# Making a later block's first keys and queries between the units of the block before it

## The edit

The keys of the wide attention (all samples) and sample 0's norm, turn, four query groups and their stores to DRAM leave the start of `block_wide` and are made in `block_self`, in places between the units of its last sample (units k = 0 to 15 of sample 3). They use buffers that are free by then: sample 0's slot of the values for the query parts, one buffer each of the stacks for the key parts. `block_wide` then begins with reads from DRAM, the values, and sample 1's norm; its ring `Q` of two more PSUM banks is gone. The diff, cut to its core:

```diff
@@ block_self @@
+        wide = Moments(b, "wide", 0)
+        wide_key_units, wide_query_units = (10, 12, 13, 14), (4, 5, 8, 9)
+        wide_keys = [a[:, 1, :, :]... for a in (qs, ks)]
+        wide_query = lambda m, part: vv[:, 0, 2 * (m % 2) + part, :].bitcast(F32R)
...
     # tensor
+            def wide_turn():
+                pe.wait_ge(s_wn, 1)
+                bank = b.R.fill(pe, "wide_turn")
+                for i in range(NT):
+                    mm = pe.transpose(bank[:, i * P:(i + 1) * P], xn[:, i, :], core.K("ident"))
+                mm.then_inc(b.R.full, 1)
+            def wide_project(m):
+                b.R.done(pe, "wide_turn")
+                bank = b.R.fill(pe, ("wide_q", m))
+                cut = m * P, m * P + P
+                three(bank, (core.W("a2q", 0, *cut), core.W("a2q", 1, *cut)), (nl, nh)).then_inc(b.R.full, 1)
+            def wide_key(m):
+                bank = b.R.fill(pe, ("wide_k", m))
+                pe.matmul(bank[:, 0:PAIR * NKE], core.X("a2k", m * P, m * P + P), wide_ctx, start=True, stop=True)\
+                    .then_inc(b.R.full, 1)
             def side(u, k):
+                if u + 1 == PAIR:
+                    if k == 2:
+                        wide_turn()
+                    if k in wide_query_units:
+                        wide_project(wide_query_units.index(k))
+                    if k in wide_key_units:
+                        wide_key(wide_key_units.index(k))
...
     # scalar: wide_hi (k == 2), the high part of each query and key (same units)
     # gpsimd: wide.gpsimd(g, 0) at k == 1
     # vector: wide_lo (k == 3), the low parts one unit later, and
+                if u + 1 == PAIR and k == 0:
+                    v.wait_ge(s_w0, 1)
+                    wide.vector(v, 0, x1(0))
+                if u + 1 == PAIR and k == 1:
+                    wide.apply(v, 0, xn, x1(0)).then_inc(s_wn, 1)
...
     # sync
+            for m in range(4):
+                b.R.done(sp, ("wide_q", m))
+                for part in range(2):
+                    sp.dma_start(core.qkd[0, 0, m, part], f32(wide_query(m, part))).then_inc(s_wq[m % 2], 16)
+            b.R.done(sp, ("wide_k", 3))
+            for part in range(2):
+                sp.dma_start(core.kw[part]..., f32(wide_keys[part])...).then_inc(s_wk, 16)
+            for parity in range(2):
+                sp.wait_ge(s_wq[parity], 64)
+            sp.wait_ge(s_wk, 32)
@@ block_wide @@
     # tensor
-            for m in range(4):
-                keys(m)
-            turn(0)
-            project(0)
-            project(1)
-            project_values(0)
-            project(2)
-            project_values(1)
-            project(3)
+            for u in range(PAIR):
+                project_values(u)
             turn(1)
-            project_values(2)
-            project_values(3)
             for piece in pieces(0):
                 scores(piece)
...
     # scalar
-            for m in range(4):
-                keys(m)
             ones(0)
-            hi(0)
-            for n in range(4):
-                project(n)
             hi(1)
...
     # vector
-            stats(0)
-            keys(0) ... keys(3), apply(0), lo(0), project(0) ... project(3)
             stats(1)
             project_values(0)
             apply(1)
+            for u in range(1, PAIR):
+                project_values(u)
             lo(1)
...
     # sync
-            b.A.done(sp, ("k", 3))
-            for us in (first, others):
-                for part in range(2):
-                    write_keys(part, us)
             read_keys(first)
-            write(0)
-            write(1)
             read(0)
-            write(2)
             read(1)
-            write(3)
             read(2)
             read_keys(others)
             read(3)
```

More of the change, by code:

```diff
@@ L1674, in block_self, with wide_query_free @@
         s_nw = b.sem("newton")
+        wide = Moments(b, "wide", 0)
+        s_w0 = b.sem("wide_first")
+        s_wn = b.sem("wide_norm")
+        s_whi = b.sem("wide_norm_hi")
+        s_wkhi = b.sem("wide_key_hi")
+        s_wphi = b.sem("wide_proj_hi")
+        s_wq = [b.sem(f"wide_q_out{i}") for i in range(2)]
+        s_wk = b.sem("wide_k_out")
+        wide_key_units, wide_query_units = (10, 12, 13, 14), (4, 5, 8, 9)
+        wide_ctx = core.ctxn.rearrange("c u n -> c (u n)")
+        wide_keys = [a[:, 1, :, :].rearrange("p q t -> p (q t)")[:, 0:4 * PAIR * NKE]
+                     .rearrange("p (u m n) -> p u m n", u=PAIR, m=4) for a in (qs, ks)]
+        wide_query = lambda m, part: vv[:, 0, 2 * (m % 2) + part, :].bitcast(F32R)
+        def wide_query_free(eng, m):
+            if m >= 2:
+                eng.wait_ge(s_wq[m % 2], 32)
+            else:
+                b.O.read(eng, ("o", 4 * (PAIR - 2) + 3))
         x = lambda u: core.toks(core.x, u)
@@ L1962, in gelus, with wide_hi, wide_project, wide_key @@
                     a.activation(hidden(u)[:, m, :], bank, ACT.Gelu, bias=core.bias[:, 8 + m:9 + m]).then_inc(b.A.free, 1)
-            def side(u, k):
+            def wide_hi():
+                bank = b.R.read(a, "wide_turn")
+                a.activation(nh, bank, ACT.Copy).then_inc(s_whi, 1)
+            def wide_project(m):
+                bank = b.R.read(a, ("wide_q", m))
+                wide_query_free(a, m)
+                a.activation(wide_query(m, 0), bank, ACT.Identity, bias=core.bias[:, 12 + m:13 + m]).then_inc(s_wphi, 1)
+            def wide_key(m):
+                bank = b.R.read(a, ("wide_k", m))
+                b.A.read(a, ("st", 4 * (STEPS - 3) + 3, 3))
+                a.activation(wide_keys[0][:, :, m, :], bank[:, 0:PAIR * NKE].rearrange("p (u n) -> p u n", u=PAIR),
+                             ACT.Identity, bias=core.bias[:, 20 + m:21 + m]).then_inc(s_wkhi, 1)
+            def side(u, k):
+                if u + 1 == PAIR:
+                    if k == 2:
+                        wide_hi()
+                    if k in wide_query_units:
+                        wide_project(wide_query_units.index(k))
+                    if k in wide_key_units:
+                        wide_key(wide_key_units.index(k))
                 if k == 2 and u + 1 < PAIR:
@@ L2030, in powers @@
                     norm.gpsimd(g, u + 1)
+                if k == 1 and u + 1 == PAIR:
+                    wide.gpsimd(g, 0)
                 if u:
@@ L2058, in _ @@
             tail.gpsimd(g, PAIR - 1)
+            g.wait_ge(s_tn, PAIR)
             rest(PAIR - 1)
@@ L2131, in last_stats, with wide_lo, wide_project, wide_key @@
                 last.vector(v, u, x1(u))
-            def mid(u, k):
+            def wide_lo():
+                bank = b.R.read(v, "wide_turn")
+                v.wait_ge(s_whi, 1)
+                v.tensor_tensor(nl, bank, f32(nh), ALU.subtract).then_inc(b.R.free, 1)
+            def wide_project(m):
+                bank = b.R.read(v, ("wide_q", m))
+                v.wait_ge(s_wphi, m + 1)
+                wide_query_free(v, m)
+                v.scalar_tensor_tensor(wide_query(m, 1), bank, core.bias[:, 12 + m:13 + m], f32(wide_query(m, 0)),
+                                       ALU.add, ALU.subtract).then_inc(b.R.free, 1)
+            def wide_key(m):
+                bank = b.R.read(v, ("wide_k", m))
+                v.wait_ge(s_wkhi, m + 1)
+                v.scalar_tensor_tensor(wide_keys[1][:, :, m, :], bank[:, 0:PAIR * NKE].rearrange("p (u n) -> p u n", u=PAIR),
+                                       core.bias[:, 20 + m:21 + m], f32(wide_keys[0][:, :, m, :]), ALU.add, ALU.subtract)\
+                    .then_inc(b.R.free, 1)
+            def mid(u, k):
+                if u + 1 == PAIR:
+                    if k == 3:
+                        wide_lo()
+                    if k - 1 in wide_query_units:
+                        wide_project(wide_query_units.index(k - 1))
+                    if k - 1 in wide_key_units:
+                        wide_key(wide_key_units.index(k - 1))
                 if k % 4 in (1, 2) and (k < 4 or u + 1 < PAIR):
@@ L2166, in side @@
                     if k == 13:
-                        last.gains(v, ch, u - 1, x1(u - 1), x1(u - 1), "ln2")
+                        ins = last.gains(v, ch, u - 1, x1(u - 1), x1(u - 1), "ln2")
+                        if u == 1:
+                            ins.then_inc(s_w0, 1)
             for kind in range(2):
@@ L2227, in _ @@
                 read(n)
+            for m in range(4):
[4 more added lines that the diff above has]
+            for part in range(2):
+                sp.dma_start(core.kw[part].rearrange("q d u m n -> (q d) (u m n)"),
+                             f32(wide_keys[part]).rearrange("p u m n -> p (u m n)")).then_inc(s_wk, 16)
+            for parity in range(2):
+                sp.wait_ge(s_wq[parity], 64)
+            sp.wait_ge(s_wk, 32)
     core.mem_a.close()
@@ L2253, in block_wide @@
         th, tl = core.nh4[:, 2, :], core.nl4[:, 2, :]
-        norm = Moments(b, "norm", 0)
```

(48 more changed lines are left out.)

## What the kernel has to compute

```python
def _mha(x, y, wq, wk, wv, ...):
    xn = _ln(x, lnx_g, lnx_b)
    yn = _ln(y, lny_g, lny_b)
    q = einsum('bsc,hcd->bhsd', xn, wq)
    k = einsum('btc,hcd->bhtd', yn, wk)
    v = einsum('btc,hcd->bhtd', yn, wv)
    a = softmax(einsum('bhsd,bhtd->bhst', q, k) * D ** (-0.5))
    o = einsum('bhst,bhtd->bhsd', a, v)          # causal mask for a1 only
    x_out = x + o @ li1_w + li1_b
    h = gelu(_ln(x_out, ln3_g, ln3_b) @ li2_w + li2_b)
    return x_out + h @ li3_w + li3_b
# a1: y = x, and ln2 behind it; a2: y = the context, x = ln2's result
```

## Baseline

| | |
|---|---|
| median of 3 runs | 1334.37 us (1332.77 to 1336.53) |
| the profiled execution's own time | 1336.31 us |
| its span in the trace | 1334.7 us |
| mean granted TensorE clock | 0.898 |
| TensorE busy | 1130.2 us, 85% |
| VectorE busy | 850.5 us, 64% |
| ScalarE busy | 668.5 us, 50% |
| GpSimd busy | 343.1 us, 26% |

### Profiler output for the unedited kernel

How to read it: one execution, slowest core, us unless ns; L and a number is a source line. 1 busy time by engine, 2 the same in 40 slices (tenths; PEclk the granted TensorE clock), 3 DMA queues, 4 the chain that set the end, 5 groups by cost and what they waited for, 6 DMA issues and landing times. The chain is left out here.

```text
span 1334.7 us, 19218 instructions
## 1 busy us (share of the span) xinstructions
PE 1130.2 (85%) x6788; PEld 730.8 (55%) x6788; DVE 850.5 (64%) x2248; ACT 668.5 (50%) x1056; POOL 343.1 (26%) x340
## 2 busy tenths in 40 slices
PE   5988899997999999999985698986599977896885
PEld 3445788784444554554434365654477755583434
DVE  6754889997868748747622556434566665757654
ACT  3655645553566656557661378763323211423661
POOL 4211200000244434434540325343200010004122
PEclk9998999997799999999996679989799966895996
DMA  6221000015345343344200676410100000002101
GB/s 171 90 56 54 16 1 1 5 60 135 100 129 141 97 111 111 107 103 123 48 1 0 200 188 176 126 41 1 53 1 1 1 16 15 0 1 62 26 23 32
DMA packets 53038, 87.58 MB, mean 66 GB/s; under 512 B 10071, under 2 KB 16351, under 8 KB 52559
## 3 DMA queue, kind: packets, MB, share of 16 engines
q1 hardware_dynamic: 51423, 85.67, 23.6%
q10 hardware_dynamic: 1520, 0.68, 0.2%
HBM read 51.59 MB, written 27.49 MB: 59 GB/s over the span
## 5 line engine op out<-in xcount | busy, mean ns | idle before, releaser
L2099 DVE TENSOR_REDUCE s_score_max<-banks 128x1 f32<-128x512 f32 x256 | 166.3, 685 | 83.1 <-PE banks L1749 82.6
L1943 ACT ACTIVATE s_weights<-banks 128x512 f32<-128x512 f32 x256 | 140.3, 595 | 98.7 <-PE banks L1767 98.1
L2051 POOL TENSOR_TENSOR s_masked<-s_weights,consts 128x512 f32<-128x512 f32 x64 | 82.1, 1283 | 178.2 <-ACT s_weights L1943 178.2
L1767 PE MATMUL banks<-s_q_stack,s_k_stack 104*128 104x512 f32 x256 | 114.2, 452 | 13.1 <-ACT s_q_stack L1934 8.0
L1749 PE MATMUL banks<-s_k_stack,s_q_stack 96*128 96x512 f32 x256 | 112.7, 451 | 13.0 <-DVE s_score_max L2099 9.0
L401 POOL TENSOR_TENSOR rstd<-var_eps,consts 128x4 f32<-128x4 f32 x28 | 29.6, 1056 | 321.1 <-DVE var_eps L393 320.9
L1767 PEld LDWEIGHTS banks<-s_q_stack,s_k_stack 104*128 104x128 f32 x256 | 48.9, 193 | 85.8 <-ACT s_weights L1943 62.8
L1611 POOL TENSOR_TENSOR rstd<-var_eps,consts 128x4 f32<-128x4 f32 x24 | 24.4, 1017 | 261.5 <-DVE var_eps L1603 137.4
L1352 ACT ACTIVATE e_gate_silu<-e_gate_clipped 128x512 f32<-128x512 f32 x64 | 40.4, 631 | 75.0 <-DVE e_gate_clipped L1427 75.0
L1749 PEld LDWEIGHTS banks<-s_k_stack,s_q_stack 96*128 96x128 f32 x256 | 51.7, 203 | 38.9 <-DVE s_score_max L2099 25.9
L1259 PE MATMUL banks<-e_w,e_hidden 128*128 128x128 f32 x512 | 68.8, 278 | 4.5 <-DVE e_hidden L1438 4.5
(11 more groups left out here) (434 smaller groups left out, 2913.5 us busy)
## 6 DMA issues: line engine op xcount, KB each, us to landing
s_q_stack<-qk_scratch SPq DMA_DIRECT2D x48, 256.0 KB, 4.0
s_k_stack<-qk_scratch SPq DMA_DIRECT2D x48, 256.0 KB, 6.1
w_q_stack<-qk_scratch SPq DMA_DIRECT2D x48, 256.0 KB, 4.2
qk_scratch<-w_q_parts SPq DMA_DIRECT2D x32, 256.0 KB, 2.4
qk_scratch<-normT_hi SPq DMA_DIRECT2D x26, 256.0 KB, 2.0
qk_scratch<-normT_lo SPq DMA_DIRECT2D x26, 256.0 KB, 2.3
L0x_q_stack<-L0x_q_parts SPq DMA_DIRECT2D x48, 64.0 KB, 2.0
L3x_q_stack<-L3x_q_parts SPq DMA_DIRECT2D x48, 64.0 KB, 2.0
```

Of the source, the lines that this page charges most:

```text
L1767: pe.matmul(bank, ks[0:STKM, n % 3, lane, kt * P:kt * P + P], qs[0:STKM, n % 3, lane, :], start=True, stop=True).then_inc(b.A.full, 1)
L1943: a.activation(weights(i)[:, lane, :], bank, ACT.Exp, scale=scale).then_inc(b.A.free, 1)
L2051: g.tensor_tensor(pm[:, i % 2, :, :], weights(i)[:, :, kt * P:(kt + 1) * P], core.K("mask").unsqueeze(1).to_broadcast([P, 4, P]), ALU.mult ...
L2099: v.tensor_reduce(mx[:, n % 2, t, lane:lane + 1], bank, AX, ALU.max).then_inc(b.D.free, 1)
```

## Timing with the edit

Run time went down by 0.8%.

| | before | after |
|---|---|---|
| median | 1332.87 us (20 runs) | 1324.99 us (20 runs) |
| lowest to highest | 1327.93 to 1343.18 | 1314.04 to 1342.35 |
| ratio to before | | 0.992, 95% interval 0.9903 to 0.9937 |
| span of the profiled execution | 1334.7 us | 1319.3 us |
| mean granted clock in it | 0.898 | 0.900 |

The ratio stands for 10.6 us less (8.4 to 12.9 us by its interval and 1332.87 us). The medians of all runs are 7.9 us apart, and the means 9.1 us, or 10.1 us without the one slow run, of 1342.35 us, which the ratio leaves out. TensorE's busy time is the same to 1.4 us.

The account below looks back on a forecast made before the run. The prediction took a serial chain to bound the wide block's start, and TensorE the first half of the self attention's last sample. 1334.4 - 15.5 + 6 = 1325 us, between 1319.5 and 1331.

Parts of the forecast that it names:

- The mechanism: Wide block's start: a serial chain (keys, norm, turn, projection, store, read back); the change takes out all but the reads.
- main term: Start of the wide block: the first exponent matmul comes 15.5 us earlier.
- the price: Self attention's last sample: the moved work adds 6 us.
- 15.5 us gained at the start: Wide block: first exponent matmul near 754.5 us instead of 770.2 us; 8.6 us from first scores to it stay.
- The sum of issue and landing times of transfers: Wide block's start: six reads issued in about 3.3 us, the last landing 4 to 6 us later, near 746 us.
- added matmul time: Self attention's last sample: four projections, the turn and eight key matmuls make 7 to 10 us, less where they overlap.
- 4 us for the queries: Last sample's first half, TensorE busy 47.1 of 49 us: the queries cost about 4 us.
- 2 us for the keys: Last sample's second half, 12.4 us of 48 free on TensorE: the keys cost perhaps 2 us.
- output tail up to the barrier: End of the self attention block: claimed to be unchanged.
- The forecast's way to a slower kernel: Last sample: nine items sharing one PSUM bank hold TensorE, 1.5 us or more each; 20 us longer, 1339 us; slower 0.05.
- the forecast's two terms: 15.5 us gained at the wide block's start and 6 us added in the self attention's last sample.

## Review

### Why the prediction was right, and where its steps were not

The kernel was forecast at 1325 us with 9.4 us less than before; measured were 1324.99 us and, by the ratio, 10.6 us less (8.4 to 12.9), with the medians 7.9 us apart. The mechanism was right, and its main term held; the price and several smaller terms did not, and that the total is so close is partly luck. The main cause of this outcome is that the wide attention no longer begins with a serial chain. Behind the barrier between the two blocks, the first scores had to wait for norm, turn, projection, store and read back, 23.3 us in all, and the first exponent matmul came 31.9 us behind the block's start. With the chain's work done earlier, only reads, values and the next sample's norm are left, and these marks stand at 8.2 and 16.9 us: 14.9 us gained. Leaving the queries' part of the chain in place, with only the keys moved, gave the first scores at 20.6 us and a time of 1330.25 us; moving the queries' part alone gave 14.2 us and 1326.23 us (the kernel before had 1333.66 us in that session). So most of the gain is the queries' chain, and the keys count once it is gone.

Point by point:

- The forecast said 15.5 us gained at the start, with first scores 7.7 us and the first exponent matmul 16.2 us behind the block's start. Measured: 14.9 us, 8.2 us and 16.9 us. This step held, and it repeats: the last mark was 31.9 and 31.6 us in two traces with the old start, and 16.9 us in two with the new one. The sum of issue and landing times of transfers, taken from the old trace, was good to half a microsecond for the first ones.
- The forecast put the added matmul time at 7 to 10 us. Its own terms at their largest make 12 us: 6 us for the projections, 1.1 us for the turn and 4.9 us for the keys, the last two at the lower clock. Nothing hangs on it, as 6 us were charged.
- The forecast charged 4 us for the queries in a stretch where TensorE was 96% busy. Measured: 2.3 us, the same in both kernels that had them (35.97 and 35.98 us for seven units) against 33.65 to 33.67 us in the four without. The term was mis-sized because whole matmul times were added, and pipelined matmuls overlap: a query projection shows 0.50, 0.39 and 0.39 us, 1.28 us in sum, but its first matmul starts only 0.80 us ahead of the matmul that follows the last. Four of them make 3.2 us, and some of that fell into TensorE's waits.
- It charged 2 us for the keys. They cost 1.0 to 1.1 us. The stretch with them was 2.6 us longer than before (30.5 us, from 27.9 us), but 1.5 us of that lie in the middle of it, where no key is made: 32 matmuls behind a pause took 5.00 us in place of 3.73 us, at a granted clock of 0.53 in place of 1.00. That middle part also was 1.3 to 2.8 us longer than before in the three kernels without keys there (5.6 to 7.1 us, from 4.3 us), and the parts around it agreed to 0.03 us in all four kernels without keys and were 1.0 to 1.1 us longer in the two with them.
- It said nothing of the steps behind the first exponent matmul, and so took them as unchanged. They were 1.6 us longer (139.3 us, from 137.7 us), 1.3 us of it at a wait for a query read 8.5 us behind the first exponent matmul. The median query read does take 8.5 us from issue to landing in place of 5.8, but that this causes the wait is not shown: the old kernel with nothing but the small wait on GpSimd added had its reads as spread out as ever, and TensorE waited 1.17 us for a query read at the same place. Its steps took 141.2 us, longer than the changed kernel's, so the 1.6 us lie within what executions differ by.
- It called the output tail up to the barrier unchanged. It became 1.7 us shorter in the profiled execution. 0.93 us of it is a small wait that the change adds: GpSimd's addition no longer runs beside VectorE's normalization, which takes 1.11 us in place of 2.04 us. 0.95 us is an out projection that took 5.46 us in place of 6.41 us, at a higher granted clock. That part's cause is open: it was short in the changed kernel without the moved items too (5.26 us) and long with the queries alone (6.48 us). With the wait alone added to the old kernel the instruction was short too (1.12 us), but the time was 1335.68 us, ratio 1.0014 (0.9992 to 1.0036), so no gain is shown for it by itself.
- The forecast's way to a slower kernel, nine items each holding TensorE's list for the one shared PSUM bank, did not come about: units 51 to 63 grew by 4.9 us in all.

The misses had both signs. Against the 9.5 us of the forecast's two terms, the pair of traces shows 10.4 us. The start gained 0.6 us less than forecast, and the items cost 3.4 us in place of 6 us (2.6 us the other way). The fall of the clock behind the pause took 1.5 us and the steps behind the first exponent matmul 1.6 us; the tail gave 1.7 us and the rest 0.3 us. In sum this is 0.9 us. The total came out as close as that because the terms off the main one cancelled, some of them chance of the two executions.

The terms that repeat from trace to trace are the 14.9 us of the start, the 2.3 us of the queries and the 1.0 to 1.1 us of the keys. They make an estimate of 11.5 us less, and 12.4 us if the 0.93 us of the shortened normalization count: both inside the interval of the runs, in its upper part.

### What to carry to other kernels

At a barrier, follow the new block's first useful instruction back to the barrier: if norm, projection, store and read back stand one behind the other there, each waiting for the last, all of it can be bought for what it costs on the busiest engine of the block before. Look for parallel chains: taking out one brings only its lead over the next. Price added matmuls by the distance between their starts, and check the price in traces of several kernels, with and without the added piece: cut the stretch between marks until the parts without the piece agree. A difference that only one pair of traces shows may be chance of either execution.

### What the runs showed of the hardware

TensorE's granted clock falls at the same place of the same work in some executions and not in others. In the pause for the GELU activations behind unit 58 of 64 in the self attention, TensorE was busy 1.31 us of 3 in the traces of the kernel before and the kernel after. In the kernel before, it then went on at the full level (2.4 GHz):

```profile
676.00:679.00 3.00, 1.31 (x4) 0.56 (x3) 0.00 (x0) 2.96 (x5) 0.00 (x0) 1.00 0.01 3
679.00:682.00 3.00, 3.00 (x24) 2.71 (x24) 0.00 (x0) 1.29 (x3) 1.26 (x1) 1.00 0.02 5
```

In the kernel after, it went on at a granted clock of 0.53, near the low level (1.2 GHz), with 12 matmuls begun in 3 us in place of 24:

```profile
673.30:676.30 3.00, 1.31 (x4) 0.50 (x3) 0.00 (x0) 2.96 (x5) 0.00 (x0) 1.00 0.00 0
676.30:679.30 3.00, 3.00 (x12) 2.60 (x13) 0.00 (x0) 1.51 (x3) 1.13 (x1) 0.53 0.00 0
```

The 32 matmuls there took 3.73 us before and 5.00 us after. All four experiment kernels showed a fall there too, of different lengths: the stretch around these matmuls took 5.55 to 7.14 us, 5.84 us after and 4.32 us before. The Trainium skill says in "TensorE: Matmul & The Clock Gate", section "What's actually happening", that the low level of 1.2 GHz is the default and that activity lifts it to 2.4 GHz. The traces agree that work at the low level is followed by the full one: behind the wide attention's first exponent matmul the granted clock is 0.50 for another 13 to 20 us in every one of the six traces, and 1.00 follows. But TensorE's busy time alone does not tell when: in the kernel after it was busy 19.0 of the 20 us from 740 to 760 us, all at 0.50, and the clock stayed there until about 768.6 us.

The mean granted clock also goes with most of the spread between executions. Over the 20 runs of the kernel after, time and mean granted clock go together with a correlation of -0.96: 1314.04 us at 0.903, 1324.48 at 0.896, 1342.35 at 0.881. One hundredth of mean clock goes with about 12 us (slope of a line through the 19 runs other than the slowest), more than the whole change brought, so terms of 1 or 2 us have to be read from the stretches of traces, of more than one, and not from the time.
